# Q/K/V stage of a macaron block: another order of its products, stores and loads

## The edit

SyncE waits for the first expert layer's sum and then issues the eight transfers of decay rows ahead of the first parts; the first Q stack is loaded by SyncE behind the first K stack instead of by GpSimd beside it, with a semaphore of its own, and GpSimd waits for both before it loads the second. The first maxima are stored by ScalarE's queue instead of SyncE's. ScalarE takes the deviation of the third pair of tiles ahead of the first part, and the splits, turns and V copies stand in another order; the last V copy stands behind the load of the exponential's table. On TensorE the products 4 and 5, the V products and the splits are spread otherwise between the scores. The last V pair is formed in bank 3 instead of bank 6, and the loop's second transposed score waits for its copy.

```diff
@@ -275,6 +275,7 @@
         s_v = sem("s_v")
         s_stk = [sem(f"s_stk{i}") for i in range(NSTK)]
         s_stq = [sem(f"s_stq{i}") for i in range(NSTK)]
+        s_first_q = sem("s_first_q")
         s_s = sem("s_s")
         s_max = sem("s_max")
         s_nm = sem("s_nm")
@@ -303,7 +304,7 @@
         LEAD = 6
         s_bank = [5, 0, 1]
         qk_bank = [2, 3, 4, 7, 2, 3, 4, 2]
-        v_bank = 6
+        v_bank = [6, 6, 6, 3]
         o_bank = [(5, 1), (2, 3)]
         NH = B * H
 
@@ -447,8 +448,6 @@
                 def load_stacks(g):
                     for it in parts_of(g):
                         sp.wait_ge(s_pd[it], 16)
-                    if g == 0:
-                        sp.wait_ge(s_cmb, NT)
                     if g >= NSTK:
                         sp.wait_ge(s_st, 3 * G * (g - NSTK + 1))
                     for dst, src in stack_rows(1, g):
@@ -459,27 +458,29 @@
                     dst = stk_k[g % NSTK][STK:STM, :, :].rearrange("a u (i t) -> a (u i) t", t=P)
                     sp.dma_start(dst, mT[g % 2][:]).then_inc(s_mr[g % 2], 16)
 
-                for it in (0, 1):
-                    store_parts(it)
-                load_stacks(0)
-                for it in (2, 3):
-                    store_parts(it)
                 def decay_rows(i):
                     for to, own in ((stk_k[i][STM:STD, :, :], rows_k), (stk_q[i][STK:STD, :, :], rows_q)):
                         n = own.shape[0]
                         sp.dma_start(to, own[:, None, :].to_broadcast([n, G, SEQ])).then_inc(s_dec, 16)
 
-                load_stacks(1)
                 sp.wait_ge(s_row, 2)
+                sp.wait_ge(s_cmb, NT)
                 for i in range(NSTK):
                     decay_rows(i)
+                for it in (0, 1):
+                    store_parts(it)
+                load_stacks(0)
+                for dst, src in stack_rows(0, 0):
+                    sp.dma_start(dst, src).then_inc(s_first_q, 16)
+                for it in (2, 3):
+                    store_parts(it)
+                load_stacks(1)
+                load_stacks(2)
                 for it in (4, 5):
                     store_parts(it)
-                for g in range(2, NSTK):
-                    load_stacks(g)
+                load_stacks(3)
                 for it in (6, 7):
                     store_parts(it)
-                store_maxima(0)
                 store_maxima(1)
                 for it in range(3, 8):
                     sp.wait_ge(s_pd[it], 16)
@@ -610,9 +611,12 @@
                     pool.tensor_tensor(res[:, t, :], res[:, t, :], ob[:], ALU.add).then_inc(s_resb, 1)
 
             pool.wait_ge(s_cmb, NT)
-            for g in range(NSTK):
-                load_queries(g)
+            pool.wait_ge(s_stk[0], 48)
+            pool.wait_ge(s_first_q, 48)
+            load_queries(1)
+            load_queries(2)
             negated(0)
+            load_queries(3)
 
             def keep_causal(n):
 
@@ -773,7 +777,7 @@
             def v_rows(r):
                 act.wait_ge(s_vp, r + 1)
                 to = V[:, 2 * r * H * VW:2 * (r + 1) * H * VW].rearrange("p (t h w) -> p t h w", t=2, w=VW)[:, :, :, 0:HD]
-                act.activation(to, bank[v_bank][:].rearrange("p (t h w) -> p t h w", t=2, w=HD), ACT.Copy)\
+                act.activation(to, bank[v_bank[r]][:].rearrange("p (t h w) -> p t h w", t=2, w=HD), ACT.Copy)\
                     .then_inc(s_v, 1)
 
             def maxima_out(g):
@@ -789,41 +793,44 @@
             for r in range(2):
                 deviation(1, r)
                 turn_high(1, r)
+            deviation(1, 2)
             part_high(0)
-            deviation(1, 2)
             part_high(1)
             part_middle(0)
             part_middle(1)
             part_low(0)
             part_low(1)
             deviation(1, 3)
+            turn_high(1, 2)
             part_high(2)
             part_high(3)
+            turn_high(1, 3)
             part_middle(2)
             part_middle(3)
-            turn_high(1, 2)
+            act.wait_ge(s_vone, 1)
+            v_rows(0)
             part_low(2)
             part_low(3)
-            act.wait_ge(s_vone, 1)
-            v_rows(0)
-            turn_high(1, 3)
-            v_rows(1)
             part_high(4)
             part_middle(4)
+            v_rows(1)
+            part_low(4)
             part_high(5)
-            part_low(4)
             part_middle(5)
             part_high(6)
             part_low(5)
+            part_middle(6)
             part_high(7)
-            part_middle(6)
+            part_low(6)
+            v_rows(2)
             part_middle(7)
+            part_low(7)
             maxima_out(0)
-            part_low(6)
-            part_low(7)
-            v_rows(2)
+            act.wait_ge(s_mts, 1)
+            act.dma_start(stk_k[0][STK:STM, :, :].rearrange("a u (i t) -> a (u i) t", t=P), mT[0][:])\
+                .then_inc(s_mr[0], 16)
+            load_table(ACT.Exp)
             v_rows(3)
-            load_table(ACT.Exp)
 
             def out_of_v(g):
                 act.wait_ge(s_pv, QT * (g + 1))
@@ -1001,9 +1008,11 @@
             ffn(0)
 
             def v_product(t):
-                r, to = t // 2, bank[v_bank][:]
+                r, to = t // 2, bank[v_bank[t // 2]][:]
                 if t % 2 == 0:
-                    if r:
+                    if r == 3:
+                        pe.wait_ge(s_pl, 6)
+                    elif r:
                         pe.wait_ge(s_v, r)
                     pe.matmul(to, ones_b[0:3, :], vb3[:, None, :].to_broadcast([3, 2, D]), start=True, stop=False,
                               skip_group_check=True)
@@ -1031,7 +1040,10 @@
                 g, u, num = n // G, n % G, QT * n + QT - 1 - i
                 if n % G == 0 and i == QT - 1:
                     pe.wait_ge(s_stk[g % NSTK], 48 * (g // NSTK + 1))
-                    pe.wait_ge(s_stq[g % NSTK], 48 * (g // NSTK + 1))
+                    if g == 0:
+                        pe.wait_ge(s_first_q, 48)
+                    else:
+                        pe.wait_ge(s_stq[g % NSTK], 48 * (g // NSTK + (g % NSTK > 0)))
                 if num >= 3:
                     pe.wait_ge(s_max, num - 2)
                 pe.matmul(bank[s_bank[num % 3]][:, 0:(i + 1) * P], stk_k[g % NSTK][0:STK, u, i * P:(i + 1) * P],
@@ -1044,6 +1056,8 @@
                     pe.wait_ge(s_mr[g % 2], 16 * (g // 2 + 1))
                 if n >= 1:
                     pe.wait_ge(s_exp, 3 * (n - 1) + i + 1)
+                elif i == 1:
+                    pe.wait_ge(s_v, NP_)
                 q, k = stk_q[g % NSTK], stk_k[g % NSTK]
                 at, to = 0, bank[2 + i]
                 for j in t_tiles[i]:
@@ -1099,50 +1113,61 @@
             pe.wait_ge(s_tlo, NP_ + 2)
             qk_product(0)
             qk_product(1)
-            for i in range(2):
-                less_part(0, i)
-                less_part(1, i)
-            qk_product(2)
+            less_part(0, 0)
+            pe.wait_ge(s_xn, NP_ + 3)
+            turn(1, 2)
+            less_part(1, 0)
+            qk_product(2, (0,))
+            less_part(0, 1)
+            less_part(1, 1)
+            qk_product(2, (1,))
             qk_product(3)
+            pe.wait_ge(s_xn, NP_ + 4)
+            turn(1, 3)
             less_part(2, 0)
             less_part(3, 0)
-            pe.wait_ge(s_xn, NP_ + 3)
-            turn(1, 2)
-            less_part(2, 1)
-            less_part(3, 1)
             pe.wait_ge(s_vb3, 1)
             v_product(0)
             v_product(1)
-            pe.wait_ge(s_xn, NP_ + 4)
-            turn(1, 3)
+            less_part(2, 1)
+            less_part(3, 1)
+            pe.wait_ge(s_tlo, 2 * NP_)
+            qk_product(4)
             v_product(2)
+            less_part(4, 0)
             v_product(3)
+            less_part(4, 1)
+            qk_product(5)
 
             def beside(n, i):
 
-                if n == 1 and i == 0:
-                    less_part(4, 0)
-                if n == 2 and i == 0:
-                    less_part(4, 1)
+                if (n, i) == (0, 0):
                     less_part(5, 0)
-                if n == 3 and i == 0:
+                    qk_product(6, (0,))
+                if (n, i) == (0, 1):
+                    qk_product(6, (1,))
+                if (n, i) == (1, 0):
                     less_part(5, 1)
-                if n == 4 and i == 0:
+                    v_product(4)
+                if (n, i) == (1, 1):
                     less_part(6, 0)
-                if n == 5 and i == 0:
+                if n == 2:
+                    qk_product(7, (i,))
+                if (n, i) == (3, 0):
                     less_part(6, 1)
+                    v_product(5)
+                if (n, i) == (3, 1):
+                    less_part(7, 0)
+                if (n, i) == (4, 0):
                     less_part(7, 1)
-                if n < 4:
-                    qk_product(4 + n, (i,))
```

(13 more changed lines are left out.)

## The program it belongs to

```python
x = x + 0.5 * ffn(layernorm(x))      # 16 experts, top 2, and a shared one
x = x + attention(layernorm(x))
x = x + 0.5 * ffn(layernorm(x))

def attention(x):
    ...
    Q, K, V = proj_split(q_w, q_b), proj_split(k_w, k_b), proj_split(v_w, v_b)
    S = jnp.einsum('hid,hjd->hij', K, Q) * SCALE
    decay = jnp.where(delta < 0, 0.0, -delta.astype(jnp.float32) ** ALPHA)
    S = jnp.where(delta < 0, -jnp.inf, S) + decay
    C = jax.nn.softmax(S, axis=-1)
    attn = jnp.einsum('hij,hjd->hid', C, V)
    return attn @ o_w.T + o_b        # heads side by side again
```

## Baseline

| what | value |
|---|---|
| time, median of 3 runs | 348.21 us (344.64 to 349.81) |
| span of the profiled execution | 348.3 us |
| TensorE, VectorE, ScalarE, GpSimd busy | 75%, 70%, 48%, 45% |
| 118 to 160 us: DMA engines busy from about 130 on, TensorE's first score | 139.53 us |
| first transposed scores of the loop | 159.82 us |
| TensorE busy in 160 to 219 us | 57.42 of 59.00 us |

### Profiler output for the unedited kernel

The page is one execution under the profiler, slowest core; times in us unless marked ns, Lnnn a source line. Parts: engine busy times, 40 slices in busy tenths (PEclk is TensorE's granted clock), DMA queues, the critical chain, the costliest instruction groups (busy, mean ns, idle before and its releaser), DMA issues.

```text
span 348.3 us, 6358 instructions
## 1 busy us (share of the span) xinstructions
PE 260.2 (75%) x1815; PEld 187.6 (54%) x1815; DVE 245.2 (70%) x800; ACT 168.0 (48%) x433; POOL 156.8 (45%) x248
## 2 busy tenths in 40 slices
PE   1827637999991788988999999988469089999900
PEld 0627525999980355544333333557257059999700
DVE  8787593788876971757899998458576018888725
ACT  3477431556553156457666677773523015655400
POOL 7207880476665003302767754310037704777620
PEclk9976865999996599998999999999859559999955
DMA  7996829155512507992533300000002261456037
GB/s 255 400 361 222 307 95 298 44 151 148 166 35 71 172 25 196 239 269 83 125 94 91 93 2 3 2 2 0 0 32 107 93 194 44 153 153 205 18 114 247
DMA packets 30472, 46.23 MB, mean 133 GB/s; under 512 B 5391, under 2 KB 23573, under 8 KB 30056
## 3 DMA queue, kind: packets, MB, share of 16 engines
q1 hardware_dynamic: 24776, 33.97, 31.5%
q0 software_dynamic: 5664, 11.87, 11.0%
HBM read 27.98 MB, written 20.61 MB: 140 GB/s over the span
## 4 chain that ended last, share of the span: by engine, by line
PE 44%; DVE 19%; DMA 11%; POOL 10%; issue 9%; ACT 4%; SPq 1%; POOLq 0%; DVEq 0%; ACTq 0%
PE bank L314 16%; PE bank L1074 6%; POOL slots_x L566 5%; PE bank L1037 5%; PE bank L1050 4%; POOL results L577 3%; PE bank L321 3%; PE bank L969 3%; DVE bank L1458 3%; DVE wl L1230 3%; DMA results<-ysb,xp 3%; DMA yg<-results 2%; DMA w_raw<-in_experts 2%; PE bank L878 2%; DVE xn L1245 2%
## 5 line engine op out<-in xcount | busy, mean ns | idle before, releaser
L577 POOL DMA_INDIRECT results<-ysb,xp x62 | 60.9, 983 | 51.5 <-issue 35.6
L1458 DVE CUSTOM_DVE_ANT_0 bank<-bank,dec 128x512 f32<-128x512 f32 (+3 forms) x128 | 60.1, 518 | 12.8 <-PE bank L1037 11.9
L842 ACT ACTIVATE ct<-bank 128x512 f32<-128x512 f32 (+1 forms) x96 | 44.7, 518 | 17.4 <-PE bank L1050 16.5
L566 POOL DMA_INDIRECT slots_x<-xn,slot x32 | 33.8, 1056 | 33.2 <-DVE slot L1307 24.2
L314 PE MATMUL bank<-wh,xT_h 128*128 x124 | 41.6, 336 | 1.5 <-DVE xT_l L1357 1.5
L722 ACT ACTIVATE xT_h<-bank 128x256 fp32r<-128x256 f32 x62 | 23.8, 385 | 38.7 <-PE bank L969 36.8
L623 POOL TENSOR_SCALAR_AFFINE_SELECT ct<-ct 128x256 f32<-128x256 f32 x64 | 24.7, 407 | 39.5 <-ACT ct L842 39.3
L676 ACT ACTIVATE sg<-bank 128x128 f32<-128x128 f32 x78 | 21.6, 277 | 38.0 <-PE bank L314 38.0
L1330 DVE TENSOR_TENSOR hm<-sg,bank 128x128 f32<-128x128 f32 x78 | 22.4, 287 | 24.8 <-ACT sg L676 24.7
L1357 DVE TENSOR_TENSOR xT_l<-bank,xT_h 128x256 fp32r<-128x256 f32 x62 | 26.3, 424 | 18.7 <-ACT xT_h L722 18.7
L1037 PE MATMUL bank<-stk_q,stk_k 96*128 96x512 bf16 (+3 forms) x128 | 34.3, 310 | 2.4 <-DMA stk_q<-parts_d 0.9
(11 more groups left out here) (188 smaller groups left out, 665.9 us busy)
## 6 DMA issues: line engine op xcount, KB each, us to landing
xp<-slots_x SPq DMA_DIRECT2D x30, 257.0 KB, 2.9
w_raw<-in_experts SPq DMA_DIRECT2D x17, 384.0 KB, 7.5
yg<-results SPq DMA_DIRECT2D x16, 256.0 KB, 4.8
slots_x<-zeros SPq DMA_DIRECT2D x2, 1285.0 KB, 11.4
parts_d<-part SPq DMA_DIRECT2D x6, 384.0 KB, 5.0
stk_k<-parts_d SPq DMA_DIRECT2D x8, 192.0 KB, 3.8
stk_q<-parts_d POOLq DMA_DIRECT2D x8, 192.0 KB, 4.4
slots_x<-zeros SPq DMA_DIRECT2D x1, 1413.5 KB, 7.2
```

The costliest lines, as they stand in the source:

```text
L566: pool.indirect_dma_start(slots_x, where, xn[:, t, :], None)\
L577: pool.indirect_dma_start(results, where, ysb[c % RING][:], None, bounds_check=4 * N - 1, oob_is_err=False).then_inc(s_ys[c % RING], 16)
L842: act.activation(ct[n % 6][:, a:b], bank[2 + i][:, 0:b - a], ACT.Exp).then_inc(s_exp, 1)
L1458: dve.tensor_tensor_reduce(s_i, s_i, dec[:, SEQ - w:SEQ], 1.0, NEG, ALU.add, ALU.max, mmax[g % 2][:, n % G * QT + i:n % G * QT + i + 1])\
```

## Timing with the edit

The edit cost 1.0% of the run time.

| | before | after |
|---|---|---|
| median of 20 runs | 348.17 us (343.46 to 351.62) | 352.03 us (346.90 to 354.71) |
| ratio | 1 | 1.0104, 95% interval 1.007 to 1.0138 |
| span of the profiled execution (its own time) | 348.3 us | 353.0 us (354.71 us) |

The change makes the kernel slower by 1.0%, about 3.6 us. The ratios are not the quotients of the medians beside them; the two differ by up to 0.5%.

The account below looks back on a forecast made before the run. The prediction took the start of the attention loop's first transposed scores, behind a chain mostly of transfers, to bound the kernel. It summed 3.8 - 6.7 = -2.9 us, kept by the loop, to 345.3 us, range 341.8 to 348.6.

Parts of the forecast that it names:

- a first score 3.8 us later: TensorE's first score in the stage ahead of the attention loop: forecast at about 143.3 us, 3.8 us later.
- a way from there to the loop 6.7 us shorter: From first score to landing of the maxima, ahead of the loop: 13.6 us instead of 20.3.
- Eight issues take about 6.9 us of SyncE's queue: Head of SyncE's queue: eight decay-row issues at about 0.85 us each, first parts stored at about 133.7 instead of 129.0.
- VectorE sets the pace behind the first score: Sixteen maxima after the first score: VectorE paces them, about 8.4 us instead of 10.2, with TensorE's other products done earlier.
- The maxima land sooner: Store of the maxima ahead of the loop: not behind two stores of parts, landing 13.6 us after the first score.
- a way in which the kernel would end no faster: First stacks held back until about 148 us by decay issues or traffic, maxima's store still 4.3 us: about 350.5 us.

## Afterwards

### Why the prediction was wrong

The main cause of the slowdown is that the decay rows are issued in SyncE's queue ahead of the first parts of Q and K (the bfloat16 pieces that go to DRAM and come back as the first stacks). With that alone put back the changed kernel took 348.07 us, 1.0021 of before, instead of 352.03 us, 1.0104; with that alone done to the old kernel it took 354.64 us, 1.0226 of before. With the same transfers still first, but issued from GpSimd's queue, the changed kernel took 347.55 us, 0.9977: their traffic still delayed the first score, but without their time in SyncE's queue the kernel was no slower than before.

The prediction forecast 345.3 us, 2.9 us less than before, as the sum of a first score 3.8 us later and a way from there to the loop 6.7 us shorter. Both terms had the right sign and both were mis-sized: counted from the first product of Q, the first score came 6.3 us later, and the way from there was 3.4 us shorter (16.9 us; 20.3 before, 13.6 forecast). The sum is 2.9 us the other way.

- **Eight issues take about 6.9 us of SyncE's queue.** Right: they ran from 126.39 to 133.35 us, and the first parts were stored at 133.40 us, 0.3 us ahead of the forecast.
- **The first score comes 3.8 us later.** This term was too small by 2.5 us. The sum had no term for a longer landing of the two stores of parts: from the first issue to the end of the second transfer they took 3.7 us before and 5.5 us after, 1.8 of the 2.5 us. With the decay rows sent from GpSimd's queue instead, the same stores were issued 4.5 us sooner and took 7.6 us, and the first score came 20.1 us after the first Q product, against 22.4 us after the change and 16.8 us with the rows put back. For the first score the time of the issues and the traffic beside the parts both count. Why the landing takes this long isn't settled: with the decay rows first in the old kernel it took only 4.0 us.
- **VectorE sets the pace behind the first score, with the sixteen maxima found about 8.4 us after it.** This step failed, and with it the second term. It left out TensorE's clock: TensorE was idle for 5.67 us before the first score, and in 145 to 151 us, right behind the wait, the granted clock was 0.51, the 1.2 GHz level; in 151 to 159 us it was 1.00. The Trainium skill (TensorE: Matmul & The Clock Gate, Part 1) has the array throttled by default and released by activity, and the trace agrees, with 0.51 and then 1.00. GpSimd could split the maxima (the largest score of each row, which the loop needs) only 11.8 us after the first score, which is the whole miss of the second term. With 22 matrix products that nothing reads added in the idle time, the clock stayed at 1.00 and the split came after 9.2 us. So 2.5 of the 3.4 us are the clock's, and without them the forecast of this step nearly holds. What the clock costs in the whole time isn't settled: the kernel with the added products took 1.0046 of before (0.9999 to 1.0094), its loop started only 0.9 us sooner after the first Q product and made its last copy of V products no sooner.
- **The maxima land sooner, since they are not issued behind two stores.** About right for the changed kernel, where this last transfer ahead of the loop took 3.50 us against 4.30 us. It doesn't hold as a rule: the sooner the maxima were ready, the longer they took, 5.06 us with TensorE kept busy and 7.61 us with the decay rows put back. That is where the gain of the new order went in the latter kernel: it had the maxima ready 4.3 us sooner than before and started its loop 1.0 us sooner. With the stores of parts 4 to 7 and the last K stack held back as well until the maxima had landed, the maxima took 5.82 us and the kernel 344.57 us, 0.9865 of before. The Trainium skill (DMA: Bandwidth & Descriptors, Queues, rings and completion order) says that SyncE's and ScalarE's queues are rings on the same 16 engines, which serve their queues in turn; that agrees with a small store in a queue of its own still taking 7.61 us among other transfers.

The prediction named a way in which the kernel would end no faster: the decay issues or their traffic hold the first stacks back until about 148 us and the maxima's store still takes 4.3 us, about 350.5 us in all. The first half came true in kind, with the first Q stack landed at 145.3 us; the store took 3.50 us, and the slower clock, which it didn't name, cost time in its place. That 350.5 us lies near the measured time is therefore partly luck, and the range, up to 348.6 us, left this way out.

### What to carry to other kernels

Work that is needed late should not stand at the head of a queue whose next entry starts a chain: here eight issues of 0.8 us each pushed a store, two loads and the first score behind them, and the engine that waited lost its clock as well. When a chain ends in a small transfer, count what else is under way at that moment, since work brought forward may only come into the thick of the other transfers: with the decay rows put back the new order gained nothing (348.07 us), and holding back 1.5 MB of stores that are needed later took it to 344.57 us. Count from a landmark at the start of the stage when the code ahead of it varies by more than the effect.

### What the runs showed of the hardware

The issue of a decay transfer (88 or 96 KB, a row repeated over four heads) took SyncE's queue 0.81 us in the median, in the kernel before with the DMA engines busy (a share of 1.05 in 139.5 to 150 us) and after the change with them largely free (0.34 in 126 to 133 us), while GpSimd issued the same transfers in about 0.6 us each.

A store of 8 KB in ScalarE's own queue took 3.50 to 3.64 us in three kernels that handed it over 33.7 us or more after the first Q product, 5.06 us in one at 33.2 us, and 5.82 and 7.61 us in the two at 27.7 us. While it was under way the DMA engines' busy share was 0.70 where it took 3.50 us and 1.07 where it took 7.61 us.

The clock that is saved ahead of one wait can be lost behind the next. In the kernel with TensorE kept busy it fell to 0.50 in 160 to 165 us, behind a wait of 2.13 us for the maxima, where the changed kernel waited 0.58 us and stayed at 1.00. From its first transposed score to its last copy the loop took 73.1 to 73.2 us in the three kernels whose clock stayed at 1.00 there, and 73.6 to 74.8 us in the five whose clock was lower at its start, the kernel before among them (0.66 in 160 to 165 us). The kernel with the decay rows put back is another of the five (0.63 in 155 to 160 us): it started its loop 1.0 us sooner than before and made its last copy only 0.2 us sooner.
